# A layer of attention and routed experts: one hand-written order for all engines is replaced by a list-scheduled order per engine

## The chip, the cores and the metric

The kernel runs on one core of a Trainium2 chip. The metric is the device time of one launch in microseconds (us), the median of several runs. The five engines of the core (PE for matmuls, ACT, DVE, POOL, and SP, which issues DMAs) each work through their own instruction list in order and wait for each other on semaphores.

## The reference

```python
xn = layernorm(x)                                  # x: 8 x 512 x 128, float32
q, k, v = xn @ wq, (xn @ w_down) @ wk_up, (xn @ w_down) @ wv_up    # 16 heads of 8
q, k = rope(q), rope(k)
scores = einsum('bqhd,bkhd->bhqk', q, k) / sqrt(8)      # key page of 32 <= query page
s = (softmax(scores) @ v) @ wo
t = xn                                             # the experts see the normed tokens
logits = silu(t @ rw1 + rb1) @ rw2 + rb2           # 8 experts
w = softmax over the two largest logits of a token
eo = silu(t @ ew1[e] + eb1[e]) @ ew2[e] + eb2[e]   # hidden 256
g = silu(t + sum over the two experts of w * eo)
out = x + s * g
```

## The kernel before

Attention goes batch by batch (8) and in groups of four heads (4 a batch), so 32 groups; a group has maxima of the scores (PE, then a DVE reduction), the negated maxima put back into the queries' stack by PE, ACT and a DMA of SP, and three steps of transposed scores, exponentials and probabilities times values. All tokens are routed first: a norm, a router matmul and logits for each batch, then the top two and a place for each of the 8192 pairs of token and expert. POOL scatters the normed rows to those places with 64 indirect DMAs, the experts run over 39 tiles of 256 rows in 10 bursts of up to four tiles, and POOL gathers the results with 64 more.

One list of steps, `STEPS`, is written by hand and every engine walks that same list, each doing the steps it has a part in. All routing stands before the first scores, the scatter is one step, the loads of the first two bursts stand at the head of group 8, the bursts in groups 9 to 18, and the gathers of one batch each in groups 20 to 27. PSUM banks for the jobs are handed out round robin in the order of the list.

Of the kernel before, what the change touches and what calls it, by code (L numbers as in the profile page):

```python
# [45 lines left out]
ZERO = GH * T * 2  # L46
DVE_GROUPS = (0, 1)

# [5 lines left out]
def maximum(G, m):  # L54
    return [("max", G // NG, NM * (G % NG) + m)] if G < NG * B else []


def opening():

    seq = [("prep", 0, 0), ("stats", 0, 0), ("norm", 0, 0), ("x_cols", 0, 0), ("proj", 0, 0), ("proj", 0, 1),  # L60
           ("split", 0, 0), ("split", 0, 1)]
    seq += [("stack", 0, g) for g in range(NG)]
    seq += [("consts", 0, 0), ("router", 0, 0), ("stats", 1, 0)] + [("norm", b, 0) for b in range(1, B)]
    seq += [("x_cols", 1, 0), ("values", 0, 0), ("logits", 0, 0), ("heads", 0, 0)]
    for b in range(1, B):
        seq += ([("x_cols", b + 1, 0)] if b + 1 < B else []) + [("router", b, 0)] + maximum(0, b - 1)[:b <= NM]
        seq += [("logits", b, 0)]
    return seq + [("exp_table", 0, 0), ("negate", 0, 0), ("heads", 0, 1), ("neg_max", 0, 0)] + maximum(1, 0) + maximum(1, 1)


def fills(b, g):

    late, nxt = b >= 1, b + 1 < B
    seq = [[], [], []]
    if g == 0:
        seq[0] += ([("values", b, 0)] if late else []) + ([("x_cols", b + 1, 1)] if nxt else [])
        seq[1] += [("proj", b + 1, 0)] if nxt else []
        seq[1] += [("heads", b, 2)]
        seq[1] += [("out_rows", b - 1, 0), ("out_rows", b - 1, 1)] if late else []
        seq[2] += [("proj", b + 1, 1), ("split", b + 1, 0)] if nxt else []  # L80
    elif g == 1:
        seq[0] += [("split", b + 1, 1), ("stack", b + 1, 0)] if nxt else []
        seq[1] += [("heads", b, 3)]
    elif g == 2:
        seq[0] += [("out_cols", b - 1, 0)] if late else []
        seq[0] += [("heads", b + 1, 0)] if nxt else []
        seq[1] += [("stack", b + 1, 1)] if nxt else []
        seq[1] += [("project", b - 1, 0)] if late else []
    else:
        seq[0] += [("heads", b + 1, 1)] if nxt else []  # L90
        seq[1] += [("stack", b + 1, 2)] if nxt else []
    if g == 0 and late:
        seq[0] += [("stack", b, 3)]
    return seq


ROUTE = [("top", 0, n) for n in range(NTOP)] + [("gap", 0, 0), ("count", 0, 0), ("ranks", 0, 0), ("places", 0, 0),
                                                 ("scatter", 0, 0), ("weights", 0, 0)]
FIRST_BURST = 9
GATHER_FROM = FIRST_BURST + NBURST + 1  # L100
COMBINE_FROM = GATHER_FROM + 3


def window(b, g, route):

    w = NG * b + g
    nb, ng = (w + 1) // NG, (w + 1) % NG
    ahead = [maximum(w + 1, 2) + maximum(w + 1, 3), maximum(w + 1, 4) + maximum(w + 1, 5),
             maximum(w + 2, 0) + maximum(w + 2, 1)]
    burst = w - FIRST_BURST  # L110
    run = 0 <= burst < NBURST
    seq = []
    if burst == -1:
        seq += [("load", i, k) for i in (0, 1) for k in tiles_of(i)]
    if GATHER_FROM <= w < GATHER_FROM + B:
        seq.append(("gather", w - GATHER_FROM, 0))
    for k, fill in enumerate(fills(b, g)):
        n = 3 * g + k
        if k == 2 and run:
            seq.append(("slots_in", burst, 0))  # L120
        seq += [("scores", b, 2 * n)] + ahead[k][0:1] + [("scores", b, 2 * n + 1)] + ahead[k][1:2]
        if n >= 1:
            seq.append(("pv", b, n - 1))
        elif b >= 1:
            seq.append(("pv", b - 1, NSTEP - 1))
        if k == 1 and nb < B:
            seq.append(("negate", nb, ng))
        seq += fill
        for _ in range(4):
            if route:  # L130
                seq.append(route.pop(0))
        if k == 1 and nb < B:
            seq.append(("neg_max", nb, ng))
    if run:
        seq += [("silu_table", burst, 0), ("layer1", burst, 0), ("layer1", burst, 1), ("layer2", burst, 0),
                ("layer2", burst, 1), ("exp_table", burst + 1, 0), ("store_rows", burst, 0)]
        if burst + 2 < NBURST:
            seq += [("load", burst + 2, k) for k in tiles_of(burst + 2)]
    if 0 <= w - COMBINE_FROM < B:
        seq.append(("combine", w - COMBINE_FROM, 0))  # L140
    if b == B - 1 and g >= 2:
        seq += [("fetch", c, 0) for c in range(3 * g - 6, 3 * g - 3)]
    return seq


def program():

    seq, route = opening(), list(ROUTE)
    for b in range(B):
        for g in range(NG):  # L150
            seq += window(b, g, route)
    last = B - 1
    seq += [("combine", c, 0) for c in range(max(0, NG * B - COMBINE_FROM), B)]
    seq += [("end_table", 0, 0), ("fetch", B - 2, 0), ("pv", last, NSTEP - 1), ("gate", 0, 0), ("gate", 1, 0),
            ("out_rows", last, 0), ("out_rows", last, 1), ("gate", 2, 0), ("gate", 3, 0), ("result", 0, 0),
            ("out_cols", last, 0), ("gate", 4, 0), ("gate", 5, 0), ("result", 1, 0), ("result", 2, 0),
            ("project", last, 0), ("gate", 6, 0), ("gate", 7, 0), ("fetch", last, 0)]
    return seq + [("result", b, 0) for b in range(3, B)]


STEPS = program()
BANKS = {"x_cols": 1, "proj": 2, "values": 1, "router": 1, "logits": 1, "max": 2, "scores": 2, "neg_max": 1, "out_rows": 2,
         "out_cols": 1, "project": 1, "ranks": 2, "slots_in": 2, "layer1": 2, "layer2": 2}
JOBS = [s for s in STEPS if s[0] in BANKS]
JOB_AT = {s: j for j, s in enumerate(JOBS)}


def counts():

    seen, count = {}, {}  # L170
    for s in STEPS:
        assert s not in count, s
        seen[s[0]] = count[s] = seen.get(s[0], 0) + 1
    return count


def placement():

    at, holder, place, freed = 0, [None] * NBANK, {}, {}
    for s in JOBS:  # L180
        n = BANKS[s[0]]
        at = (at + at % n) % NBANK
        place[s] = slice(at, at + n)
        freed[s] = sorted({h for h in holder[at:at + n] if h}, key=JOB_AT.get)
        holder[at:at + n] = [s] * n
        at = (at + n) % NBANK
    return place, freed


COUNT = counts()  # L190
PLACE, FREED = placement()


def build(nc, x, wq, w_down, wk_up, wv_up, wo, rw1, rb1, rw2, rb2, ew1, eb1, ew2, eb2,
          cos_t, sin_t, ident_c, key_rows, query_rows, head_mask, rank_c, out):
    ctx = ExitStack()
    with ctx:
# [69 lines left out]
        y_out = work[:, BURST * HALVES * ROWS:].rearrange("p (k a d) -> p k a d", k=BURST, a=2)  # L267
        lg = work[:, 0:10 * BT * NE].rearrange("p (i t e) -> p i t e", i=10, t=BT)
# [87 lines left out]
        def _(sp):  # L356
# [64 lines left out]
            def project(b, _):  # L421
                sp.wait_ge(s_ready, b + 1)
                sp.dma_start(s_rows[b], s_sb[:].rearrange("p t e -> p (t e)")).then_inc(s_stored, 16)

            def fetch(b, _):

                if b == 0:
                    sp.wait_ge(y_ready, 2 * NBURST)
                    sp.wait_ge(heads_ready[NG - 1], GH * B)
                    sp.wait_ge(lo_ready, 2 * B)  # L430
                sp.wait_ge(s_stored, 16 * b + 16)
# [4 lines left out]
            def result(b, _):  # L436
# [3 lines left out]
            run({"stack": stack, "neg_max": maxima, "load": load, "store_rows": store_rows, "project": project,  # L440
                 "fetch": fetch, "result": result})
# [4 lines left out]
        def _(pe):  # L446
# [26 lines left out]
            def values(b, n):  # L473
                ps = take(pe, ("values", b, n))
                for t in range(TT):
                    last = mm(ps[:, 0, t * E:(t + 1) * E], x_col[:, b % 2, t * P:(t + 1) * P], w_v[:], start=True, stop=True)
                last.then_inc(slot_full, 1)

            def router(b, n):
# [4 lines left out]
                mm(ps[:, 0, :], w_in[:, 2, :], x_col[:, b % 2, :], start=True, stop=True).then_inc(slot_full, 1)  # L484
# [256 lines left out]
        def _(dve):  # L741
# [349 lines left out]
```

## Time and profile before

| | |
|---|---|
| median of 3 runs | 744.5 us (743.71 to 747.18) |
| profiled execution | 753.45 us, its span 751.6 us |
| PE busy | 530.5 us (71% of the span) |
| DVE busy | 387.7 us (52%) |
| ACT busy | 336.9 us (45%) |
| POOL busy | 135.1 us (18%) |
| mean granted TensorE clock | 0.841 of full speed |
| POOL waiting for the experts' rows before the gathers | 319.6 us |

An engine's busy time is the time in which it ran an instruction; waits and the issue of DMAs are not in it. The granted clock is the share of TensorE's full speed that the chip allowed. The shares are averages over stages that differ much, so stretches of the span are read below.

### The profile page before, as it was taken

To read this page: it belongs to the slowest core of one execution; us is meant where nothing else is said; L and a number is where in the kernel's file an instruction comes from. 1 tells how busy PE (TensorE), PEld (TensorE's weight loads), DVE (VectorE), ACT (ScalarE), POOL (GpSimd) and SP (SyncE) were. 2 spreads that over 40 slices of the span, in tenths; PEclk is the share of its full clock that TensorE was granted. 3 is DMA by queue.
4 is the path that set the end of the run, shared out by engine and by line. 5 is a ranking of instruction groups with operands and counts; after the bars stand their busy time and mean duration, and the time that the engine had idled before them with its cause. 6 is when DMAs were issued, how large, how long until landed. Compare 5 with 4: busy or idle time off the path is not lost.

```text
span 751.6 us, 9062 instructions
## 1 busy us (share of the span) xinstructions
PE 530.5 (71%) x3223; PEld 350.3 (47%) x3223; DVE 387.7 (52%) x696; ACT 336.9 (45%) x500; POOL 135.1 (18%) x141
## 2 busy tenths in 40 slices
PE   3158846030189889898989989898398875778782
PEld 1045523010055455666757766665254553444451
DVE  3713765110067667345564445554276656655646
ACT  1064513000045544666667756674155533334553
POOL 3200006777300000000000000003400044444400
PEclk9659868555589999899999999999598999768987
DMA  7770001211010226155534454422101111212147
GB/s 208 167 298 1 3 21 39 74 52 52 30 23 22 50 75 176 23 163 149 148 80 126 138 146 122 123 65 65 42 15 45 38 51 50 64 51 51 30 135 229
DMA packets 64388, 64.60 MB, mean 86 GB/s; under 512 B 11064, under 2 KB 48056, under 8 KB 64088
## 3 DMA queue, kind: packets, MB, share of 16 engines
q1 hardware_dynamic: 53616, 47.89, 23.6%
q0 software_dynamic: 4096, 8.40, 4.0%
q10 hardware_dynamic: 6632, 7.74, 3.3%
q8 instruction: 26, 0.43, 0.2%
q14 instruction: 18, 0.15, 0.1%
HBM read 32.27 MB, written 21.24 MB: 71 GB/s over the span
## 4 chain that ended last, share of the span: by engine, by line
PE 47%; DVE 20%; another core or an unknown queue 9%; issue 9%; ACT 8%; ACTq 3%; DMA 1%; POOL 1%; DVEq 0%; SPq 0%; POOLq 0%
DVE row_max L847 9%; PE ring L510 9%; PE wide L550 6%; PE ring L605 5%; PE ring L595 5%; PE ring L530 4%; ACT probs L705 4%; PE ring L470 3%; PE ring L533 3%; PE ring L518 3%; DVE k_head L841 2%; PE ring L534 2%; DVE o_cols L860 1%; ACT xn L660 1%
## 5 line engine op out<-in xcount | busy, mean ns | idle before, releaser
L847 DVE TENSOR_REDUCE row_max<-ring 128x4 f32<-128x512 f32 (+2 forms) x192 | 197.9, 1044 | 217.4 <-PE ring L510 110.9
L705 ACT ACTIVATE probs<-ring 128x768 f32<-128x768 f32 (+1 forms) x192 | 167.5, 883 | 176.9 <-PE ring L530 95.5
L510 PE MATMUL ring<-k_head,q_stack 108*128 108x256 f32 (+2 forms) x512 | 140.0, 382 | 54.2 <-issue 26.0
L1042 POOL DMA_INDIRECT pair_in<-y_rows,place x64 | 61.1, 955 | 451.3 <-DMA y_rows<-work 319.6
L510 PEld LDWEIGHTS ring<-k_head,q_stack 108*128 108x128 f32 x512 | 92.4, 223 | 86.8 <-ACT probs L705 49.4
L530 PE MATMUL ring<-q_stack,k_head 128*128 128x512 f32 (+1 forms) x256 | 89.3, 433 | 13.8 <-DVE row_max L847 9.4
L550 PE MATMUL wide<-probs,v_cols 128*32 128x512 f32 (+3 forms) x1024 | 98.0, 481 | 0.4 <-ACT probs L705 0.4
L1030 POOL DMA_INDIRECT slot_rows<-xn,place x64 | 61.9, 967 | 97.0 <-DVE place L950 77.8
L533 PE MATMUL ring<-q_stack,k_head 128*128 128x256 f32 x128 | 44.9, 366 | 34.8 <-issue 29.9
L530 PEld LDWEIGHTS ring<-q_stack,k_head 128*128 128x128 f32 x256 | 44.6, 206 | 47.4 <-issue 20.4
L684 ACT COPY rows<-ring 8x512 f32<-8x512 f32 x32 | 18.4, 575 | 106.1 <-PE ring L518 55.5
L518 PE MATMUL ring<-ident,neg_max 128*8 128x128 f32 x128 | 23.1, 312 | 56.3 <-DVE neg_max L853 30.5
L533 PEld LDWEIGHTS ring<-q_stack,k_head 128*128 128x128 f32 x128 | 30.1, 235 | 39.6 <-issue 33.0
L518 PEld LDWEIGHTS ring<-ident,neg_max 128*8 128x8 f32 x128 | 9.9, 92 | 77.0 <-DVE neg_max L853 42.7
L968 DVE TENSOR_TENSOR work<-ring,area 128x256 f32<-128x256 f32 x39 | 14.8, 420 | 55.6 <-PE ring L605 55.5
L694 ACT ACTIVATE k_head<-k_stack,hmask 128x512 fp32r<-128x512 f32 x64 | 40.7, 710 | 0.0
L550 PEld LDWEIGHTS wide<-probs,v_cols 128*32 128x32 f32 x1024 | 24.5, 113 | 33.6 <-issue 23.0
L534 PE MATMUL ring<-q_stack,k_head 128*128 128x256 f32 x128 | 39.8, 326 | 0.0
L605 PE MATMUL ring<-area,work 128*128 128x128 f32 x312 | 37.5, 278 | 0.8 <-ACT work L727 0.8
L605 PEld LDWEIGHTS ring<-area,work 128*128 128x128 f32 x312 | 35.6, 192 | 4.2 <-ACT work L727 4.2
L727 ACT ACTIVATE work<-ring,area 128x256 f32<-128x256 f32 x78 | 30.5, 476 | 15.1 <-PE ring L595 15.1
L595 PE MATMUL ring<-slots_t,area 128*128 128x256 f32 x156 | 36.1, 384 | 0.0
(120 smaller groups left out, 547.5 us busy)
## 6 DMA issues: line engine op xcount, KB each, us to landing
area<-w_pack SPq DMA_DIRECT2D x39, 321.0 KB, 3.5
area<-slot_rows SPq DMA_DIRECT2D x39, 128.0 KB, 4.0
y_rows<-work SPq DMA_DIRECT2D x39, 128.0 KB, 2.0
k_stack<-roped_hi SPq DMA_DIRECT2D x64, 64.0 KB
q_stack<-roped_hi SPq DMA_DIRECT2D x64, 64.0 KB
slot_rows<-probs ACTq DMA_DIRECT2D x2, 2048.0 KB, 13.3
k_stack<-roped_lo SPq DMA_DIRECT2D x32, 64.0 KB
q_stack<-roped_lo SPq DMA_DIRECT2D x32, 64.0 KB
```

The lines of the kernel that those rows point to most:

```text
L510: last = mm(ps[:, at // T, at % T:at % T + width], q_stack[0:MAX0, g, i * P:(i + 1) * P], k_head[0:MAX0, GH * g + r, 0:width], start=True, ...
L518: last = turned(ps[0:MAX_SLOT, 0, i * P:(i + 1) * P], neg_max[:, g, i, :], ident[:])
L530: last = mm(ps[:, r, j * P:T], k_head[:, h, j * P:(j + 1) * P], q_stack[:, g, j * P:T], start=True, stop=True)
L533: mm(ps[:, r, 0:2 * P], k_head[:, h, 3 * P:T], q_stack[:, g, 2 * P:T], start=True, stop=True)
L534: last = mm(ps[:, r, 2 * P:T], k_head[:, h, 2 * P:3 * P], q_stack[:, g, 2 * P:T], start=True, stop=True)
L550: last = mm(wide[g % 2][32 * r:32 * r + 32, dst:T], v_cols[:, tile, GH * g + r, :], probs[:, n % 2, r, src:src + T - dst], start=(tile == ...
L595: last = mm(ps[:, c % 2, f * ROWS:(f + 1) * ROWS], w_ring[:, BURST * (burst % 2) + c, f * P:(f + 1) * P], slots_t[:, c * ROWS:(c + 1) * RO ...
L605: last = mm(ps[:, c % 2, a * E:(a + 1) * E], hidden[:, c, f, a * P:(a + 1) * P], w_ring[:, BURST * (burst % 2) + c, HID + f * E:HID + (f + ...
L705: activation(probs[:, n % 2, 2 * half:2 * half + 2, lo:T], ps[:, :, lo:T], ACT.Exp, scale=SCALE).then_inc(exp_done, 1)
L847: reduce(row_max[:, g, i, heads[0]:heads[-1] + 1], ps[:, :, 0:(i + 1) * P], AX, ALU.max).then_inc(max_done, 1)
L1030: G.indirect_dma_start(slot_rows, bass.IndirectOffsetOnAxis(ap=place[:, which, t:t + 1], axis=0), xn[:, t, :], None).then_inc(scattered, 16)
L1042: G.indirect_dma_start(pair_in[:, b % 2, which, t * E:(t + 1) * E], None, y_rows, bass.IndirectOffsetOnAxis(ap=place[:, which, at:at + 1], ...
```

## The change

The one list is gone. `agenda()` names each engine's part of each step with a place (in groups of heads, counted from the first scores), an estimated cost and what it comes after; `program()` simulates the five engines, lets each take the step that can begin first among the next 16 of its own list (a step's distance in the list counts 0.1 us each), and so makes an order for each engine. PSUM banks are handed out in pairs, as the simulation frees them, with at most three jobs waiting for ACT and two for DVE.

- Maxima stand 1.46 groups ahead of their scores, the negated rows 0.78; heads 1.73.
- Norms, router and logits of batches 1 to 7 are placed within group 0 and the start of group 1, the top two at group 1.97; the statistics come in three parts. The routing's transposed tokens have a buffer of their own.
- Scatter and gather are cut into 22 chunks of three indirect DMAs; a chunk waits until a named step of probabilities times values is done, one chunk per step, from group 3 for the scatter and group 23 for the gather.
- Bursts are one group apart from group 11.41 on, the loads of a burst at the burst's place.
- The packing of the experts' weights and the zeroing of the slots are single steps, spread over the first groups; the zeros come from another buffer.
- Gates and results of six batches come before the end of the attention.

```diff
-FIRST_BURST = 9
-GATHER_FROM = FIRST_BURST + NBURST + 1
-COMBINE_FROM = GATHER_FROM + 3
+AT = dict(proj=(-0.34, -0.02, 0.42, 1.53, 2.06, 0.31), router=(0.29, 0.09), heads=-1.73, max=-1.46, max_step=0.06, neg=-0.78, pv=0.65,
+          stats=-0.2, route=1.97, scatter=3, burst=(11.41, 1), load=-0.07, gather=23)
+LOOK, DRIFT = 16, 0.1
+HELD = {"act": 3, "dve": 2}
...
+    def job(place, step, cost, drain, drain_cost, *after, drain_after=()):
+        add(place, "pe", step, cost, *after)
+        add(place, drain, step, drain_cost, (("pe", step), 0.2), *drain_after)
...
+            for m, (i, heads) in enumerate(MAXIMA):
+                job(at + AT["max"] + AT["max_step"] * m, ("max", b, NM * g + m), len(heads) * max(2, i + 1) * P / 2200 + 0.06,
+                    "dve", len(heads) * (i + 1) * P / 960 + 0.17, ((engine, ("heads", b, g)), 0.1))
...
+    for i in range(NBURST):
+        at, tiles = AT["burst"][0] + AT["burst"][1] * i, tiles_of(i)
+        for k in tiles:
+            add(at - AT["load"] + 0.1 * (k % BURST), "sp", ("load", i, k), 1.3, (("pool", ("scatter", NCHUNK - 1, 0)), 2.5),
+                *([(("pe", ("layer2", i - 2, 1)), 0.2)] if i >= 2 else []))
...
+    while any(left.values()):
+        picks = [c for c in map(candidate, ENGINES) if c]
+        _, t, e, step = min(picks, key=lambda c: c[1])
+        left[e].remove(step)
+        order[e].append(step)
+        free[e] = done[e, step] = t + spec[e, step][0]
...
-        def run(do):
-            for kind, b, n in STEPS:
-                if kind in do:
-                    do[kind](b, n)
+        def walk(engine, do):
+            for kind, b, n in ORDER[engine]:
+                do[kind](b, n)
...
+            def scatter(c, n):
+
+                if c == 0:
+                    pool.wait_ge(place_ready, 1)
+                    pool.wait_ge(zeroed, 16 * NZERO)
+                    pool.wait_ge(xn_ready, B)
+                pool.wait_ge(pv_done, 3 * AT["scatter"] + c + 1)
+                for t, which in (divmod(k, 2) for k in chunk_of(c)):
+                    G.indirect_dma_start(slot_rows, bass.IndirectOffsetOnAxis(ap=place[:, which, t:t + 1], axis=0),
+                                         xn[:, t, :], None).then_inc(scattered, 16)
```

## Rows read from the trace of the kernel before

**Rows 1.** Stretches: from:to, length, busy us (instructions) of each engine, clock, DMA share, GB/s.
```profile
100.00:150.00 50.00, 18.08 (x98) 11.93 (x98) 20.91 (x54) 10.42 (x14) 26.16 (x27) 0.64 0.18 51
150.00:200.00 50.00, 6.83 (x26) 3.82 (x26) 2.80 (x4) 1.52 (x3) 35.75 (x38) 0.50 0.16 50
...
300.00:400.00 100.00, 91.64 (x601) 65.71 (x600) 52.62 (x84) 66.71 (x103) 0.00 (x0) 0.97 0.44 117
...
600.00:650.00 50.00, 36.52 (x220) 21.99 (x219) 32.82 (x61) 20.48 (x28) 20.23 (x22) 0.90 0.19 51
650.00:700.00 50.00, 37.45 (x215) 23.45 (x213) 28.70 (x57) 19.02 (x25) 18.21 (x20) 0.76 0.19 49
```

**Rows 2.** Chain that ended last, within 0 to 100 us: start, duration, engine, tile, line.
```profile
39.35 10.78 ACT xn L660 x28
...
79.73 1.22 PE ring L530 x2
```

**Rows 3.** ACT's exponentials (L705) alone: busy us and count in a stretch.
```profile
250.00:300.00 50.00, 18.79 (x22) 0.94 0.38 105
```

More of the change, by code:

```diff
@@ L45 @@
 B2, B1 = HID + HALVES * E, HID + HALVES * E + E
-ZERO = GH * T * 2
+ZERO = 4 * TT * E
 DVE_GROUPS = (0, 1)
+CHUNK = 3
+NCHUNK = -(-2 * BT // CHUNK)
+EARLY = 6
+NPACK, NZERO = 6, 5
+ROUTED = (0, 1, 4, B)
+BANKS = {"x_cols": 1, "proj": 2, "values": 1, "router": 1, "logits": 1, "max": 2, "scores": 2, "neg_max": 1, "out_rows": 2,
+         "out_cols": 1, "project": 1, "ranks": 2, "slots_in": 2, "layer1": 2, "layer2": 2}
+ENGINES = ("pe", "act", "dve", "sp", "pool")
+AT = dict(proj=(-0.34, -0.02, 0.42, 1.53, 2.06, 0.31), router=(0.29, 0.09), heads=-1.73, max=-1.46, max_step=0.06, neg=-0.78, pv=0.65,
+          stats=-0.2, route=1.97, scatter=3, burst=(11.41, 1), load=-0.07, gather=23)
@@ L50, in tiles_of @@
+LOOK, DRIFT = 16, 0.1
+HELD = {"act": 3, "dve": 2}
 def tiles_of(burst):
     return range(BURST * burst, min(NTILE, BURST * burst + BURST))
[L54 to L68, printed above, removed]
@@ L71, in fills @@
[L71 to L94, printed above, removed]
@@ L97 @@
-ROUTE = [("top", 0, n) for n in range(NTOP)] + [("gap", 0, 0), ("count", 0, 0), ("ranks", 0, 0), ("places", 0, 0),
-                                                 ("scatter", 0, 0), ("weights", 0, 0)]
-FIRST_BURST = 9
-GATHER_FROM = FIRST_BURST + NBURST + 1
-COMBINE_FROM = GATHER_FROM + 3
[L104 to L143, printed above, removed]
@@ L146, in program @@
-def program():
[L148 to L158, printed above, removed]
@@ L161, with chunk_of @@
[L161 to L165, printed above, removed]
-def counts():
[L170 to L173, printed above, removed]
-    return count
[L177 to L187, printed above, removed]
+def chunk_of(c):
+    return range(CHUNK * c, min(2 * BT, CHUNK * c + CHUNK))
@@ new lines, in last_chunk, with group_of, pv_at, agenda @@
+def last_chunk(b):
+    return (2 * TT * b + 2 * TT - 1) // CHUNK
+def group_of(b):
+    return max(k for k, lo in enumerate(ROUTED) if lo <= b)
+def pv_at(n):
+    return ("pe", ("pv", *divmod(min(n, NSTEP * B - 1), NSTEP)))
+def agenda():
+    todo = []
+    def add(place, engine, step, cost, *after):
+        todo.append((place, len(todo), engine, step, cost, after))
+    def job(place, step, cost, drain, drain_cost, *after, drain_after=()):
+        add(place, "pe", step, cost, *after)
+        add(place, drain, step, drain_cost, (("pe", step), 0.2), *drain_after)
+    def chunk(kind, place, first, c, *after):
+        add(place, "pool", (kind, c, 0), 1.27 * len(chunk_of(c)), (pv_at(first + c), 0.2), *after)
+    add(-2, "pe", ("prep", 0, 0), 7.2)
+    add(-2, "dve", ("norm", 0, 0), 7.3)
+    add(-1.95, "dve", ("prep", 0, 0), 1.4, (("pe", ("prep", 0, 0)), 0.1))
+    add(-2, "act", ("prep", 0, 0), 7.6)
+    add(-1.87, "dve", ("consts", 0, 0), 1.8, (("dve", ("split", 0, 1)), 0))
+    for k, lo in enumerate(ROUTED[1:-1]):
+        cols = TT * (ROUTED[k + 2] - lo)
+        add(AT["stats"] + 0.01 * k, "dve", ("stats", lo, 0), 0.2 * cols + 1.3, (("dve", ("split", 0, 1)), 0))
+        add(AT["stats"] + 0.01 * k, "pool", ("stats", lo, 0), 0.17 * cols + 0.5, (("dve", ("stats", lo, 0)), 0.1))
+    for k in range(NZERO):
+        add(0.1 + 0.2 * k, "act", ("zero", k, 0), 0.7)
+    for k in range(NPACK):
+        add((-1.89, -1.88)[k] if k < HALVES else 0.8 * k - 0.4, "act", ("pack", k, 0), (6.0, 4.0)[k] if k < HALVES else 1.3)
+    for b in range(B):
+        w0, before = NG * b, NSTEP * b - 1
+        routing = -1.9 if b == 0 else AT["router"][0] + AT["router"][1] * b
+        xn = ("act", ("norm", b, 0)) if b else ("dve", ("norm", 0, 0))
+        if b:
+            add(routing - 0.01, "act", ("norm", b, 0), 1.55, (("pool", ("stats", ROUTED[group_of(b)], 0)), 0.1))
+        job(routing, ("x_cols", b, 0), 0.5, "act", 0.62, (xn, 0.1),
+            *([(("pe", ("router", b - 1, 0)), 0)] if b >= 2 else []))
+        r_at = routing + 0.01 if b else -0.95
+        job(r_at, ("router", b, 0), 0.95, "act", 0.7, (("act", ("x_cols", b, 0)), 0.1),
+            *([(("pe", ("logits", b - 2, 0)), 0)] if b >= 2 else []))
+        job(r_at + 0.01, ("logits", b, 0), 0.9, "dve", 0.2, (("act", ("router", b, 0)), 0.1))
+        first = [w0 - NG + p for p in AT["proj"]] if b else (0, -1.89, -1.89, -1.88, -1.88, -1.86)
+        if b:
+            job(first[0], ("x_cols", b, 1), 0.5, "act", 0.62, (xn, 0.1),
+                *([(("pe", ("values", b - 2, 0)), 0)] if b >= 2 else []))
+        x_t = ("act", ("x_cols", b, 1 if b else 0))
+        for which in range(2):
+            job(first[1 + which], ("proj", b, which), 1.9, "dve", 1.24, (x_t, 0.1), (("dve", ("prep", 0, 0)), 0.1),
+                *([(("pe", ("proj", b, 0)), 0)] if which else []),
+                drain_after=[(("dve", ("split", b - 1, which)), 0)] if b else [(("dve", ("prep", 0, 0)), 0)])
+        for which in range(2):
+            add(first[3 + which], "dve", ("split", b, which), 1.85, (("dve", ("proj", b, which)), 0.05),
+                *([(("dve", ("split", b, 0)), 0)] if which else []),
+                *([(("sp", ("stack", b - 1, g)), 2.0) for g in range(NG)] if b and not which else []))
+        job(w0 - 0.2, ("values", b, 0), 0.95, "dve", 0.7, (x_t, 0.1), *([(pv_at(before), 0.2)] if b else []))
+        for g in range(NG):
+            at, used = w0 + g, [(pv_at(NSTEP * (b - 1) + 3 * g + 2), 0.2)] if b else []
+            engine = "dve" if g in DVE_GROUPS else "act"
+            add(first[5] + (g if b else 0.01 * g), "sp", ("stack", b, g), 3.8, (("dve", ("split", b, 1)), 0.1), *used)
+            add(at + AT["heads"] if b or g > 1 else -1.8 + 0.02 * g, engine, ("heads", b, g), 1.9 if engine == "dve" else 2.6,
+                (("sp", ("stack", b, g)), 2.0), *used, *([(("dve", ("consts", 0, 0)), 0.1)] if b == 0 else []))
+            for m, (i, heads) in enumerate(MAXIMA):
+                job(at + AT["max"] + AT["max_step"] * m, ("max", b, NM * g + m), len(heads) * max(2, i + 1) * P / 2200 + 0.06,
+                    "dve", len(heads) * (i + 1) * P / 960 + 0.17, ((engine, ("heads", b, g)), 0.1))
+            add(at + AT["neg"], "dve", ("negate", b, g), 0.37, (("dve", ("max", b, NM * g + NM - 1)), 0.05))
+            job(at + AT["neg"] + 0.01, ("neg_max", b, g), 0.5, "act", 0.59, (("dve", ("negate", b, g)), 0.1))
+            add(at + AT["neg"] + 0.02, "sp", ("neg", b, g), 0.65, (("act", ("neg_max", b, g)), 0.1))
+            for j in range(3):
+                n = 3 * g + j
+                for half in range(2):
+                    job(at + j / 3 + 0.08 * half, ("scores", b, 2 * n + half), 0.41 if j == 1 else 0.53, "act",
+                        0.82 if j else 1.03, (("sp", ("neg", b, g)), 2.0),
+                        *([(("act", ("exp_table", 0, 0)), 0)] if b == n == 0 else []),
+                        drain_after=[(pv_at(NSTEP * b + n - 2), 0.2)] if NSTEP * b + n >= 2 else ())
+                add(at + j / 3 + AT["pv"], "pe", ("pv", b, n), (0.95, 0.75, 0.9)[j], (("act", ("scores", b, 2 * n + 1)), 0.1),
+                    *([(("dve", ("values", b, 0)), 0.1)] if n == 0 else []),
+                    *([(("dve", ("o_copy", *divmod(w0 + g - 2, NG))), 0.1)] if j == 0 and w0 + g >= 2 else []))
+            add(at + 2 / 3 + AT["pv"] + 0.02, "dve", ("o_copy", b, g), 0.7, (("pe", ("pv", b, 3 * g + 2)), 0.2),
+                *([(("dve", ("out_rows", b - 1, 1)), 0)] if b else []))
+        for half in range(2):
+            job(w0 + NG + 0.4 + 0.02 * half, ("out_rows", b, half), 0.95, "dve", 0.8, (("dve", ("o_copy", b, NG - 1)), 0.1))
+        job(w0 + NG + 0.8, ("out_cols", b, 0), 0.5, "act", 0.62, (("dve", ("out_rows", b, 1)), 0.1))
+        job(w0 + NG + 1.1, ("project", b, 0), 0.95, "act", 0.62, (("act", ("out_cols", b, 0)), 0.1))
+        add(w0 + NG + 1.15, "sp", ("s_out", b, 0), 0.65, (("act", ("project", b, 0)), 0.1))
+    add(-0.3, "act", ("exp_table", 0, 0), 1.3, *[(("act", ("router", b, 0)), 0) for b in range(B)])
+    at, prev = AT["route"], [(("dve", ("logits", b, 0)), 0.05) for b in range(B)]
+    for n in range(NTOP):
+        add(at + 0.03 * n, "dve", ("top", 0, n), 0.45, *prev)
+        prev = [(("dve", ("top", 0, n)), 0.06)]
+    add(at + 0.4, "dve", ("count", 0, 0), 4.5, *prev)
+    job(at + 0.41, ("ranks", 0, 0), 1.3, "dve", 3.0, (("dve", ("count", 0, 0)), 0.1),
+        drain_after=[(("act", ("zero", NZERO - 1, 0)), 8)])
+    add(at + 0.42, "dve", ("places", 0, 0), 3.6, (("dve", ("ranks", 0, 0)), 0.1))
+    add(at + 2.0, "dve", ("gap", 0, 0), 0.2, *prev)
+    add(at + 2.1, "act", ("gap", 0, 0), 0.3, (("dve", ("gap", 0, 0)), 0.1))
+    add(at + 2.3, "dve", ("weights", 0, 0), 0.3, (("act", ("gap", 0, 0)), 0.1))
+    for c in range(NCHUNK):
+        chunk("scatter", AT["scatter"] + c / 3, 3 * AT["scatter"], c, *([(("dve", ("places", 0, 0)), 0.1)] if c == 0 else []))
+        chunk("gather", AT["gather"] + c / 3, 3 * AT["gather"], c,
+              *([(("sp", ("store_rows", NBURST - 1, 0)), 2.5)] if c == 0 else []),
+              *[(("dve", ("combine", b - 2, 0)), 0.1) for b in range(2, B) if 2 * TT * b in chunk_of(c)])
+    for i in range(NBURST):
[3 more added lines that the diff above has]
+                *([(("pe", ("layer2", i - 2, 1)), 0.2)] if i >= 2 else []))
+        job(at, ("slots_in", i, 0), 0.22 * len(tiles) + 0.05, "act", 0.22 * len(tiles) + 0.17,
+            *[(("sp", ("load", i, k)), 3.5) for k in tiles])
+        add(at + 0.01, "act", ("silu_table", i, 0), 1.3, (("act", ("slots_in", i, 0)), 0))
+        for q in range(2):
+            n = len([k for k in tiles if k % BURST // 2 == q])
+            job(at + 0.02 + 0.01 * q, ("layer1", i, q), 0.95 * n, "act", 0.96 * n, (("act", ("slots_in", i, 0)), 0.1),
+                drain_after=[(("act", ("silu_table", i, 0)), 0)])
+        add(at + 0.05, "act", ("exp_table", i + 1, 0), 1.3, (("act", ("layer1", i, 1)), 0))
+        for q in range(2):
+            n = len([k for k in tiles if k % BURST // 2 == q])
+            job(at + 0.06 + 0.01 * q, ("layer2", i, q), 0.95 * n, "dve", 0.43 * n, (("act", ("layer1", i, q)), 0.1),
+                drain_after=[(("sp", ("store_rows", i - 1, 0)), 2.0)] if i else ())
+        add(at + 0.2, "sp", ("store_rows", i, 0), 0.65 * len(tiles), (("dve", ("layer2", i, 1)), 0.1))
+    end = NG * B
+    add(end - 0.8, "act", ("silu_table", NBURST, 0), 1.3, *[(("dve", ("combine", b, 0)), 0) for b in range(EARLY)])
+    add(end - 0.7, "act", ("exp_table", NBURST + 1, 0), 1.3, *[(("act", ("gate", b, 0)), 0) for b in range(EARLY)])
+    add(end + 1, "act", ("end_table", 0, 0), 1.3, (("act", ("scores", B - 1, NEXP - 1)), 0))
+    for b in range(B):
+        add(AT["gather"] + last_chunk(b) / 3 + 0.7, "dve", ("combine", b, 0), 2.4, (("pool", ("gather", last_chunk(b), 0)), 2.2),
+            (("dve", ("weights", 0, 0)), 0))
+        add(end - 0.75 + 0.01 * b if b < EARLY else end + 1.1, "act", ("gate", b, 0), 0.7, (("dve", ("combine", b, 0)), 0.1),
+            (("act", ("silu_table", NBURST, 0) if b < EARLY else ("end_table", 0, 0)), 0))
+        free = [(("dve", ("split", B - 1, 1)), 0.1)] if b < NG else [
+            (("dve" if g in DVE_GROUPS else "act", ("heads", B - 1, g)), 0.1) for g in range(NG)]
+        add(end - 1 + 0.02 * b if b < B - 1 else end + 1.3, "sp", ("fetch", b, 0), 1.3, (("sp", ("s_out", b, 0)), 2.0),
+            (("dve", ("layer2", NBURST - 1, 1)), 0.1), *free)
+        add(end + 0.5 + 0.05 * b, "dve", ("result", b, 0), 1.5, (("act", ("gate", b, 0)), 0.1), (("sp", ("fetch", b, 0)), 2.5))
+        add(end + 0.55 + 0.05 * b, "sp", ("result", b, 0), 0.65, (("dve", ("result", b, 0)), 0.1))
+    return sorted(todo, key=lambda t: t[:2])
@@ new lines, in program, with candidate @@
+def program():
+    todo = agenda()
+    spec = {(engine, step): (cost, after) for _, _, engine, step, cost, after in todo}
+    assert len(spec) == len(todo)
+    left = {e: [step for _, _, engine, step, _, _ in todo if engine == e] for e in ENGINES}
+    drain = {step: e for e, step in spec if step[0] in BANKS and e != "pe"}
+    pairs, holder, held = [0.0] * (NBANK // 2), [None] * (NBANK // 2), {}
+    order, place, freed = {e: [] for e in ENGINES}, {}, {}
+    free, done, silu = dict.fromkeys(ENGINES, 0.0), {}, None
+    def candidate(e):
+        best, kinds = None, set()
+        for i, step in enumerate(left[e][:LOOK if e != "pool" else 1]):
+            if step[0] in kinds:
+                continue
+            kinds.add(step[0])
+            if e == "act" and silu is not None and step[0] not in ("layer1", "gate", "exp_table"):
+                continue
+            after = spec[e, step][1]
+            if any(task not in done for task, _ in after):
+                continue
+            t = max([free[e]] + [done[task] + lag for task, lag in after])
+            if e == "pe" and step in drain:
+                open_at = [p for p in pairs if p is not None]
+                if not open_at or sum(r == drain[step] for r in held.values()) >= HELD[drain[step]]:
+                    continue
+                t = max(t, min(open_at))
+            if best is None or t + DRIFT * i < best[0]:
+                best = (t + DRIFT * i, t, e, step)
+        return best
+    while any(left.values()):
+        picks = [c for c in map(candidate, ENGINES) if c]
+        assert picks, {e: left[e][:3] for e in ENGINES}
+        _, t, e, step = min(picks, key=lambda c: c[1])
+        left[e].remove(step)
+        order[e].append(step)
+        free[e] = done[e, step] = t + spec[e, step][0]
+        if e == "act":
+            silu = step if step[0] == "silu_table" else None if step[0] == "exp_table" else silu
+        if e == "pe" and step in drain:
+            k = min((p, i) for i, p in enumerate(pairs) if p is not None)[1]
+            pairs[k], held[step] = None, drain[step]
+            place[step], freed[step], holder[k] = slice(2 * k, 2 * k + BANKS[step[0]]), holder[k], step
+        elif step in held and e == held[step]:
+            pairs[place[step].start // 2] = free[e] + 0.15
+            del held[step]
+    return order, place, freed, done
@@ L190 @@
+ORDER, PLACE, FREED, DONE = program()
+JOB_AT = {s: j for j, s in enumerate(s for s in ORDER["pe"] if s[0] in BANKS)}
+def counts():
+    count = {}
+    for steps in ORDER.values():
+        seen = {}
+        for s in steps:
+            seen[s[0]] = seen.get(s[0], 0) + 1
+            assert count.setdefault(s, seen[s[0]]) == seen[s[0]] or s[0] not in BANKS, s
+    return count
 COUNT = counts()
-PLACE, FREED = placement()
 def build(nc, x, wq, w_down, wk_up, wv_up, wo, rw1, rb1, rw2, rb2, ew1, eb1, ew2, eb2,
@@ L267, in build @@
         y_out = work[:, BURST * HALVES * ROWS:].rearrange("p (k a d) -> p k a d", k=BURST, a=2)
+        x_route = work[:, 10 * BT * NE:10 * BT * NE + T]
         lg = work[:, 0:10 * BT * NE].rearrange("p (i t e) -> p i t e", i=10, t=BT)
@@ L333, in take @@
         def take(pe, step):
-            for prev in FREED[step]:
+            prev = FREED[step]
+            if prev:
                 pe.wait_ge(done_of[prev[0]], COUNT[prev])
@@ L428, in fetch @@
                     sp.wait_ge(y_ready, 2 * NBURST)
-                    sp.wait_ge(heads_ready[NG - 1], GH * B)
                     sp.wait_ge(lo_ready, 2 * B)
+                elif b == NG:
+                    for g in range(NG):
+                        sp.wait_ge(heads_ready[g], GH * B)
                 sp.wait_ge(s_stored, 16 * b + 16)
@@ L438, in result @@
                 sp.dma_start(out[b].rearrange("(t p) e -> p t e", p=P), s_all[:, TT * b:TT * b + TT, :]).then_inc(stored, 16)
-            run({"stack": stack, "neg_max": maxima, "load": load, "store_rows": store_rows, "project": project,
-                 "fetch": fetch, "result": result})
+            walk("sp", {"stack": stack, "neg": maxima, "load": load, "store_rows": store_rows, "s_out": s_out,
+                        "fetch": fetch, "result": result})
             sp.wait_ge(stored, 16 * B)
@@ L699, in scores @@
                 lo = (0, P, P)[n % 3]
-                if b == 0 and e == 0:
-                    act.wait_ge(zeroed, 16 * -(-(NTILE * ROWS // P * E) // ZERO))
                 if NSTEP * b + n >= 2:
@@ L778, in row_stats @@
             def row_stats(first, n):
-                lo, hi = (TT, BT) if first else (0, TT)
+                lo, hi = (TT * b for b in ROUTED[group_of(first):group_of(first) + 2])
                 if first:
@@ L924, in ranks @@
             def ranks(b, n):
+                dve.wait_ge(zeroed, 16 * NZERO)
                 ps = wait_full(dve, ("ranks", b, n))
@@ L1010, in _ @@
                    allow_small_or_imprecise_dtypes=True)
-            G.memset(v_cols[:], 0.0).then_inc(prep_pool, 1)
-            G.memset(probs[:], 0.0).then_inc(prep_pool, 1)
             def row_stats(first, n):
-                pool.wait_ge(var_ready, first + 1)
+                pool.wait_ge(var_ready, group_of(first) + 1)
                 pool.wait_ge(prep_dve, 1)
-                cut = slice(TT, BT) if first else slice(0, TT)
+                lo, hi = (TT * b for b in ROUTED[group_of(first):group_of(first) + 2])
@@ L1018, in row_stats @@
+                cut = slice(lo, hi)
                 G.tensor_tensor(rstd[:, cut], var_eps[:, cut], half_exp[:, cut], ALU.pow).then_inc(rstd_ready, 1)
                 if first:
-                    pool.wait_ge(rstd_ready, 2)
+                    pool.wait_ge(rstd_ready, group_of(first) + 1)
                     G.tensor_tensor(shift[:, cut], mean_neg[:, cut], rstd[:, cut], ALU.mult).then_inc(shift_ready, 1)
-            def scatter(b, n):
-                pool.wait_ge(place_ready, 1)
-                pool.wait_ge(zeroed, 16 * -(-(NTILE * ROWS // P * E) // ZERO))
-                pool.wait_ge(xn_ready, B)
-                for t in range(BT):
-                    for which in range(2):
-                        G.indirect_dma_start(slot_rows, bass.IndirectOffsetOnAxis(ap=place[:, which, t:t + 1], axis=0),
-                                             xn[:, t, :], None).then_inc(scattered, 16)
@@ new lines, in gather @@
+            def gather(c, n):
+                if c == 0:
+                    pool.wait_ge(y_stored, 16 * NTILE)
+                pool.wait_ge(pv_done, min(3 * AT["gather"] + c, NSTEP * B - 1) + 1)
+                for k in chunk_of(c):
+                    at, which = divmod(k, 2)
+                    b, t = divmod(at, TT)
+                    if k % (2 * TT) == 0 and b >= 2:
+                        pool.wait_ge(mixed, b - 1)
+                    G.indirect_dma_start(pair_in[:, b % 2, which, t * E:(t + 1) * E], None, y_rows,
+                                         bass.IndirectOffsetOnAxis(ap=place[:, which, at:at + 1],
+                                                                   axis=0)).then_inc(pairs_in[b % 2], 16)
@@ L1050 @@
+            row_stats(0, 0)
+            G.memset(v_cols[:], 0.0).then_inc(prep_pool, 1)
+            G.memset(pair_in[:], 0.0).then_inc(prep_pool, 1)
+            walk("pool", {"stats": row_stats, "scatter": scatter, "gather": gather})
 _INS = ["L0_attn_x", "L0_attn_wq", "L0_attn_w_down", "L0_attn_wk_up", "L0_attn_wv_up", "L0_attn_wo",
```

98 lines of the change are left out of this document (45 added, 53 removed).

## The prediction

> Where nothing holds it up the kernel is bound by TensorE: from 300 to 400 us PE is busy 91.6 of 100 us at a granted clock of 0.97 [rows 1]. The change touches the stretches where it is held up. From 100 to 200 us PE is busy 24.9 us, mostly at the lower clock, while POOL issues the scatter [rows 1]: the loads of the first bursts stand in SP's one list behind the scatter and ahead of the stack and the negated rows of later groups, so the attention stops until the scatter has landed. In the new order the scatter is spread over seven groups and the loads come after it. At 0.64 and 0.50 of full speed those 24.9 us are about 15 us of work; at the busy share of 300 to 400 us they need about 17, and some of DVE's routing chain remains, so I take off 75 us.
>
> The first scores come at 79.7 us, behind the norms of all batches and seven routers [rows 2]. I expect them at about 42 us, but roughly 20 us of router work moves into the groups: 18 us off. From 600 to 700 us PE is busy 74.0 of 100 us beside the gathers [rows 1]; at 92% that work takes 80, and a part of the same is to be had from 500 to 600 and at the end: 32 us off. I give back 10 us for estimated costs that the fixed orders have wrong and for POOL working beside DVE. The sum is 744.5 - 75 - 18 - 32 + 10 = 629.5. As a cross-check, 22 exponentials in 50 us [rows 3] make a group without experts 13.6 us, and nothing in the new order shortens that.
>
> The strongest way to the other side: the orders are fixed from estimates, and if one engine's next step comes late (a load in SP's list, a PSUM pair held for DVE), all queues behind it stand still group after group; 4 us in each of 32 groups would eat the whole gain and end at about 760 us.
>
> I predict 629 us, 8 times in 10 between 598 and 672; faster by over 0.5% with 0.94, within 0.5% 0.02, slower 0.04.

## The result and the profile after

| | before | after |
|---|---|---|
| median of 4 runs | 745.84 us (743.71 to 749.76) | 580.04 us (577.15 to 582.93) |
| ratio | | 0.7772, 95% interval 0.772 to 0.7825 |
| profiled execution, its span | 753.45 us, 751.6 us | 579.71 us, 577.9 us |
| PE busy | 530.5 us (71%) | 493.6 us (85%) |
| DVE busy | 387.7 us (52%) | 386.9 us (67%) |
| ACT busy | 336.9 us (45%) | 332.7 us (58%) |
| mean granted TensorE clock | 0.841 | 0.94 |

DVE and ACT did the same work. PE's idle time fell from 221.1 us (751.6 - 530.5) to 84.3 us (577.9 - 493.6), and the same 3223 matmuls took 36.9 us less, at a granted clock of 0.94 instead of 0.841.

Stretches of the changed kernel that answer to [rows 1] (from:to, length, busy us and instructions of PE, weight loads, DVE, ACT and POOL, then clock, DMA share, GB/s):

```profile
100.00:150.00 50.00, 41.67 (x265) 26.28 (x264) 35.53 (x54) 24.41 (x34) 23.72 (x24) 0.93 0.23 61
150.00:200.00 50.00, 43.46 (x279) 25.96 (x280) 33.75 (x51) 25.65 (x35) 27.12 (x28) 0.90 0.23 62
300.00:400.00 100.00, 98.72 (x694) 73.45 (x693) 55.42 (x88) 74.11 (x118) 0.00 (x0) 1.00 0.52 143
450.00:500.00 50.00, 42.31 (x282) 26.26 (x282) 39.43 (x71) 24.23 (x33) 29.62 (x32) 0.97 0.41 114
500.00:550.00 50.00, 40.08 (x254) 24.12 (x256) 38.67 (x77) 32.18 (x46) 27.99 (x30) 0.90 0.36 98
```

From 100 to 200 us POOL issues scatters here too, yet PE is busy 85.1 us of 100 where it was 24.9. From 300 to 400 us, the stretch of the bursts, PE went from 91.6 us at a clock of 0.97 to 98.7 us at 1.00.

The chain that ended last, in the changed kernel around its first scores (start, duration, engine, tile, line), answers to [rows 2]:

```profile
60.73 1.55 ACT xn L764 x4
...
76.05 0.95 PE ring L590 x8
77.01 0.58 PE ring L630 x2
77.59 0.02 issue
77.61 1.95 ACT probs L807 x2
```

The first scores (line 630) come at 77.0 us, hardly sooner than the 79.7 us of before: the last logits (line 590) still stand in front of them. ACT's exponentials alone, in three groups without a burst, answer to [rows 3]:

```profile
424.30:456.60 32.30, 15.27 (x19) 1.00 0.24 60
```

That is 10.2 us for the six exponentials of a group, against 13.6 us before.

Each group ends with DVE's copy of its output, so the starts of those 32 copies divide the span at the same outputs in every kernel; routing, maxima, scatter and gathers can lie in other stretches. Times in us, read off the traces; the last five columns are those of the changed kernel and of the experiments below:

| stretch | before | after | late bursts | paced, old list | changed, not paced | short lead | list order |
|---|---|---|---|---|---|---|---|
| start to copy of group 0 | 103.1 | 85.7 | 104.8 | 104.8 | 83.4 | 90.3 | 95.1 |
| groups 1 and 2 | 109.7 | 26.3 | 109.6 | 38.8 | 25.8 | 28.2 | 32.8 |
| groups 3 to 8 | 87.4 | 87.2 | 87.0 | 106.5 | 146.7 | 80.1 | 92.3 |
| groups 9 to 20 (all bursts of before and after) | 262.5 | 225.2 | 252.3 | 253.1 | 219.3 | 240.5 | 248.3 |
| groups 21 to 31 | 170.1 | 136.1 | 185.4 | 176.8 | 178.4 | 148.6 | 147.4 |
| rest | 18.8 | 17.4 | 18.6 | 18.8 | 17.4 | 17.0 | 18.4 |

The gain of 173.7 us between the two spans is 17.4 before the first copy, 83.4 in groups 1 and 2, 37.3 in groups 9 to 20, 34.0 in groups 21 to 31 and 1.6 in the rest and groups 3 to 8. (The medians differ by less, 165.8 us: the profiled execution of before took 7.6 us more than its median.)

### The profile page after: what moved, and what is told of

Its sections match the earlier page's. It is cut to its first block, busy times and chain, and to the rows that moved or that the text cites. A ratio compares the mean times of both kernels' runs of the same rounds, so it can differ in the third digit from the quotient of the medians.

```text
span 577.9 us, 9046 instructions
## 1 busy us (share of the span) xinstructions
PE 493.6 (85%) x3223; PEld 327.5 (57%) x3223; DVE 386.9 (67%) x704; ACT 332.7 (58%) x504; POOL 135.9 (24%) x143
## 4 chain that ended last, share of the span: by engine, by line
PE 65%; DVE 8%; ACT 7%; issue 7%; SPq 5%; DMA 4%; another core or an unknown queue 3%; POOL 1%; ACTq 0%; POOLq 0%; DVEq 0%
PE ring L610 14%; PE wide L650 12%; PE ring L630 10%; PE ring L695 5%; PE ring L705 5%; DVE row_max L946 4%; ACT probs L807 4%; PE ring L569 4%; PE ring L633 2%; PE ring L618 2%; PE ring L662 2%; PE ring L634 2%; PE ring L676 1%; SPq L487 1%
## 5 line engine op out<-in xcount | busy, mean ns | idle before, releaser
L807 ACT ACTIVATE probs<-ring 128x768 f32<-128x768 f32 (+1 forms) x192 | 163.8, 879 | 145.6 <-PE ring L630 57.2
L610 PE MATMUL ring<-k_head,q_stack 108*128 108x256 f32 (+2 forms) x512 | 128.0, 371 | 30.2 <-issue 17.3
L610 PEld LDWEIGHTS ring<-k_head,q_stack 108*128 108x128 f32 x512 | 79.5, 204 | 75.9 <-issue 37.3
L630 PE MATMUL ring<-q_stack,k_head 128*128 128x512 f32 (+1 forms) x256 | 84.6, 432 | 13.8 <-ACT probs L807 6.2
L650 PE MATMUL wide<-probs,v_cols 128*32 128x512 f32 (+3 forms) x1024 | 93.1, 461 | 1.2 <-ACT probs L807 1.2
L1129 POOL DMA_INDIRECT slot_rows<-xn,place x64 | 62.9, 983 | 100.5 <-PE wide L650 80.1
L630 PEld LDWEIGHTS ring<-q_stack,k_head 128*128 128x128 f32 x256 | 43.5, 202 | 40.4 <-issue 22.0
L633 PE MATMUL ring<-q_stack,k_head 128*128 128x256 f32 x128 | 36.5, 308 | 3.5 <-ACT probs L807 2.1
L705 PE MATMUL ring<-area,work 128*128 128x128 f32 x312 | 36.6, 275 | 0.0
L705 PEld LDWEIGHTS ring<-area,work 128*128 128x128 f32 x312 | 35.7, 192 | 1.2 <-ACT work L829 1.2
L940 DVE TENSOR_SCALAR k_head<-k_stack,hmask 128x512 fp32r<-128x512 f32 x64 | 27.1, 485 | 13.8 <-DMA k_stack<-roped_lo 13.6
L633 PEld LDWEIGHTS ring<-q_stack,k_head 128*128 128x128 f32 x128 | 24.0, 188 | 18.9 <-issue 7.6
L695 PEld LDWEIGHTS ring<-slots_t,area 128*128 128x128 f32 x156 | 29.1, 190 | 9.4 <-ACT slots_t L823 4.5
L634 PE MATMUL ring<-q_stack,k_head 128*128 128x256 f32 x128 | 33.1, 281 | 0.0
L569 PE MATMUL ring<-x_col,w_att 128*128 128x512 f32 x64 | 32.4, 634 | 0.7 <-ACT x_col L770 0.7
```

The source lines that it names most:

```text
L569: last = mm(ps[:, term, :], w_att[:, 2 * which + term, :], x_col[:, b % 2, :], start=True, stop=True)
L610: last = mm(ps[:, at // T, at % T:at % T + width], q_stack[0:MAX0, g, i * P:(i + 1) * P], k_head[0:MAX0, GH * g + r, 0:width], start=True, ...
L630: last = mm(ps[:, r, j * P:T], k_head[:, h, j * P:(j + 1) * P], q_stack[:, g, j * P:T], start=True, stop=True)
L633: mm(ps[:, r, 0:2 * P], k_head[:, h, 3 * P:T], q_stack[:, g, 2 * P:T], start=True, stop=True)
L634: last = mm(ps[:, r, 2 * P:T], k_head[:, h, 2 * P:3 * P], q_stack[:, g, 2 * P:T], start=True, stop=True)
L650: last = mm(wide[g % 2][32 * r:32 * r + 32, dst:T], v_cols[:, tile, GH * g + r, :], probs[:, n % 2, r, src:src + T - dst], start=(tile == ...
```

## What held the kernel up before, in the two traces

The hole of before lies in groups 1 and 2, although the loads that the prediction blames stand at the head of group 8. These lines of the kernel before (start, duration, engine, line, operation, tile; in brackets the idle time ahead of it and what ended it) show its beginning:

```profile
127.31 1.02 ACT L705 ACTIVATE probs<-ring 128x1024 f32<-128x1024 f32 x1 [0.40 <-PE ring L530]
...
128.29 0.62 PE L530 MATMUL ring<-q_stack,k_head 128*128 128x384 f32 x2
...
129.70 0.62 PE L530 MATMUL ring<-q_stack,k_head 128*128 128x384 f32 x2 [0.32 <-DVE row_max L847]
130.10 0.96 POOL L1030 DMA_INDIRECT slot_rows<-xn,place  x1 [0.30 <-issue]
131.37 0.96 POOL L1030 DMA_INDIRECT slot_rows<-xn,place  x1 [0.30 <-issue]
...
143.52 0.69 DVE L860 COPY o_cols<-wide 128x512 f32<-128x512 f32 x1 [13.88 <-remote]
...
149.32 0.81 ACT L705 ACTIVATE probs<-ring 128x768 f32<-128x768 f32 x1 [20.98 <-remote]
...
150.18 1.22 PE L510 MATMUL ring<-k_head,q_stack 108*128 108x512 f32 x2 [19.87 <-issue]
...
154.17 1.23 DVE L847 TENSOR_REDUCE row_max<-ring 128x2 f32<-128x1024 f32 x1 [8.18 <-remote]
...
159.82 0.81 ACT L705 ACTIVATE probs<-ring 128x768 f32<-128x768 f32 x1 [9.69 <-remote]
...
164.67 1.23 DVE L847 TENSOR_REDUCE row_max<-ring 128x2 f32<-128x1024 f32 x1 [9.28 <-remote]
...
166.14 0.17 DVE L853 SCALAR_TENSOR_TENSOR neg_max<-row_max,neg_max 128x16 fp32r<-128x16 f32 x1
...
166.37 1.02 PE L518 MATMUL ring<-ident,neg_max 128*8 128x128 f32 x4 [13.10 <-issue]
```

PE's scores of 128.29 us are done at 128.9 us, and the exponentials that need them start at 149.3; those of 129.70 us are done at 130.3, and their exponentials start at 159.8. Up to 149.3 us POOL issues one indirect DMA every 1.26 us, and the only other work is DVE's copy at 143.5 us with four multiplications and six of SP's DMAs behind it. "Remote" means that no instruction ending just then explains the release. The trace's record of semaphores does: four increments in a row of the semaphore that PE raises after each job arrive at 149.24, 154.15, 159.74 and 164.65 us, for jobs that had ended at 128.9, 129.4, 130.3 and 151.4 us, and ACT or DVE goes on within 0.09 us of each (149.32, 154.17, 159.82, 164.67). The ends of matmuls are modelled in a profile, but PE works in order and had begun the job behind the third at 150.18 us, 9.6 us before the third one's increment. So the work was done, and the news of it was late, while POOL went on issuing.

The news of the other engines was not late. Not every increment stands in the record, but of those between 116 and 198 us that do, the 17 of ACT and DVE all come within 0.02 us of the end of their work, and PE goes on behind them at once: at 150.18 us behind exponentials that ended at 150.13, and at 166.37 us behind negated maxima that ended at 166.31.

The releases put down to "remote" in the whole kernel before (engine, tile, line; us in total, times, longest):

```profile
DVE row_max L847 <- remote: 94.4, 11, 39.9
ACT probs L705 <- remote: 53.3, 7, 21.0
DVE o_cols L860 <- remote: 13.9, 1, 13.9
ACT rows L684 <- remote: 8.0, 1, 8.0
```

and those of ACT and DVE in the changed kernel, whose POOL stops every three DMAs until a step of the attention is done:

```profile
ACT probs L807 <- remote: 18.5, 4, 5.6
DVE row_max L946 <- remote: 7.8, 4, 3.3
...
DVE o_cols L957 <- remote: 1.7, 3, 0.7
```

## The experiments

Three theories. A: a run of indirect DMAs on POOL holds up the semaphores of all other engines, and the change wins by breaking the runs. B, the prediction's: SP's loads wait for the scatter in front of everything behind them. C: the order of the engines' lists carries the gain.

**Late bursts.** The kernel before with one number changed, so that the loads come after the scatter.

```diff
-FIRST_BURST = 9
+FIRST_BURST = 11
```

> The kernel before with the bursts, the loads ahead of them, the gathers and the combines two groups later (first burst in group 11 instead of 9), nothing else; POOL still issues its 64 scatters in one run and its gathers in runs of eight. Theory A (a run of indirect DMAs on POOL holds up the semaphores of all other engines while it lasts; the list order is not to blame): the hole of 83 us in groups 1 and 2 stays, the time is 735 to 755 us. Theory B, the one of the prediction (SP's loads wait for the scatter in front of everything behind them): the loads now come after the scatter, the hole closes and the time is 665 to 690 us. Theory C (the gain is the order of the engines' lists): 735 to 755 us, as A; the next kernel tells the two apart.

Measured: 764.87 us (759.54 to 768.69) against 753.5 us of before measured beside it, ratio 1.0183 (1.0131 to 1.0234), above the ranges of all three theories. Groups 1 and 2 took 109.6 us as before, so B falls. The 15.3 us lost in groups 21 to 31, where the gathers now come later, are more than the 10.2 us won in groups 9 to 20.

**Paced, old list.** The same, with POOL's waits of the changed kernel.

```diff
-FIRST_BURST = 9
+FIRST_BURST = 11
...
             def scatter(b, n):
...
+                        if (2 * t + which) % 3 == 0:
+                            pool.wait_ge(pv_done, 3 * 2 + (2 * t + which) // 3 + 1)
...
             def gather(b, n):
...
+                        if (2 * at + which) % 3 == 0:
+                            pool.wait_ge(pv_done, 3 * GATHER_FROM + (2 * at + which) // 3 + 1)
```

> The kernel before with the bursts two groups later, as the kernel of the same call that does this alone, and with POOL's scatters and gathers paced as in the changed kernel: before each third indirect DMA POOL waits for the next step of probabilities times values, from group 2 for the scatter and group 22 for the gather. The one hand-written list stays. Theory A (a run of indirect DMAs on POOL holds up the others): the 83 us of groups 1 and 2 go, some 15 us of the gathers' stretch as well, about 15 us come back in groups 2 to 9, beside which the scatter now runs: 640 to 680 us. Theory B (SP's loads behind the scatter): the same as the kernel with the late bursts alone, within 10 us. Theory C (the order of the lists): 730 to 755 us.

Measured: 700.34 us (698.92 to 704.6), ratio to before 0.9319 (0.9265 to 0.9373); against the late bursts alone, 764.87 us, 64.5 us less. It is right between the theories: the pacing alone is worth far more than C allows and less than A forecast. Groups 1 and 2 fell from 109.6 to 38.8 us, 19.5 us came back in groups 3 to 8, beside the scatter, and 8.6 us were won in groups 21 to 31.

**Changed, not paced.** The changed kernel without POOL's two waits.

```diff
-                pool.wait_ge(pv_done, 3 * AT["scatter"] + c + 1)
...
-                pool.wait_ge(pv_done, min(3 * AT["gather"] + c, NSTEP * B - 1) + 1)
```

> The changed kernel without POOL's two waits for a step of probabilities times values, so that the 64 scatters go out in one run as soon as the places are known, and the gathers in runs that only the pair buffers hold up; all orders stay. Theory A (a run of indirect DMAs on POOL holds up the others): a hole of some 65 us opens again after about 130 us and some 20 us are lost in the gathers' stretch: 640 to 680 us. Theories B and C (the order of the lists carries the gain): 575 to 595 us.

Measured: 672.97 us (670.17 to 673.37), ratio to before 0.8934 (0.8891 to 0.8978), as A forecast for the waits. Against the changed kernel the loss lies where POOL issues: 59.5 us in groups 3 to 8 and 42.3 us in groups 21 to 31. The stretch of the scatter in it (columns as in the windows above):

```profile
110.00:150.00 40.00, 4.51 (x18) 3.00 (x16) 0.00 (x0) 5.22 (x8) 30.24 (x33) 0.54 0.18 55
150.00:195.00 45.00, 12.12 (x52) 5.99 (x53) 8.66 (x13) 3.12 (x5) 21.65 (x23) 0.54 0.11 34
```

PE is busy 16.6 us of 85, and the releases by "remote" are back:

```profile
DVE row_max L946 <- remote: 108.3, 7, 46.6
ACT probs L807 <- remote: 77.7, 7, 39.5
```

Without the pacing, then, the hole is back, and still the kernel is 10.7% faster than before. Both parts are needed for the measured gain:

| | POOL in runs | POOL paced by threes |
|---|---|---|
| hand-written list (late bursts) | 764.87 us | 700.34 us |
| the rest of the change, with the simulated orders | 672.97 us | 580.04 us |

Pacing takes 64.5 us off one row and 92.9 us off the other, the rest of the change 91.9 and 120.3 us off the columns (medians of two sets of runs, in which the kernel before took 753.5 and 745.84 us). That rest is more than the orders: the places of the steps, the spread routing, PSUM banks handed out in pairs and a buffer more come with them, and the paced old list starts its scatter and gathers one group sooner. What in it does it? Two more runs, the pacing kept.

**Short lead.**

```diff
-AT = dict(proj=(-0.34, -0.02, 0.42, 1.53, 2.06, 0.31), router=(0.29, 0.09), heads=-1.73, max=-1.46, max_step=0.06, neg=-0.78, pv=0.65,
+AT = dict(proj=(-0.34, -0.02, 0.42, 1.53, 2.06, 0.31), router=(0.29, 0.09), heads=-1.3, max=-1.0, max_step=0.06, neg=-0.45, pv=0.65,
```

> The changed kernel with the maxima 1.0 groups ahead of their scores instead of 1.46, the negated rows 0.45 instead of 0.78 and the heads 1.3 instead of 1.73; pacing, costs and the choice of the orders as they are. It asks what of the part that pacing does not explain (the paced kernel with the hand-written list took 700.3 us, the changed one 580.0) comes from the lead. Theory L (the lead of maxima and negated rows takes DVE's chain off PE's path: in the kernel before PE stood 56.3 us in front of the transposes of the negated maxima, in the changed one 1.4): 610 to 650 us, and that wait comes back with some tens of us. Theory S (each engine takes the step that can begin first, whatever the lead): 575 to 597 us.

Measured: 607.13 us (605.47 to 608.88), ratio to before 0.8146 (0.8107 to 0.8184), where the changed kernel has 0.7772. L and S are both missed, L by 3 us. The lead is worth 4.8% (0.8146 / 0.7772), but not by the wait that L named: PE waits in front of the transposes 4.7 us, not some tens. The loss shows one step later. PE's first scores of a group, the changed kernel's line before that of the short lead (busy, mean ns, then idle before and what ended it):

```profile
L630 PE MATMUL ring<-q_stack,k_head 128*128 128x512 f32 x128 | 46.3, 474 | 6.9 <-issue 2.9 <-ACT probs L807 1.6 <-DMA q_stack<-rows 1.5
```

```profile
L630 PE MATMUL ring<-q_stack,k_head 128*128 128x512 f32 x128 | 44.6, 453 | 14.3 <-DMA q_stack<-rows 7.5 <-DVE row_max L946 2.0 <-DVE rope_t L917 1.8
```

The wait for SP's DMA of the negated rows grew from 1.5 to 7.5 us, and ACT's idle time in front of the exponentials (line 807) from 145.6 to 169.7 us, 133.1 us of it now put down to these scores (57.2 before). The time is lost in groups 9 to 31, 27.8 us; how much of it is the wait for the DMA is not shown.

**List order.**

```diff
-LOOK, DRIFT = 16, 0.1
+LOOK, DRIFT = 16, 2
```

> The changed kernel with a step's distance in its engine's list counted as 2 us instead of 0.1 us, so that an engine leaves the order of the agenda's places only for a step that begins much earlier; the leads, the pacing and the costs stay. Theory S (each engine takes the step that can begin first): 630 to 690 us, towards the 700.3 us of the hand-written list with paced indirect DMAs. Theory L (the lead of maxima and negated rows carries the gain, and it stays here): 575 to 600 us.

Measured: 635.45 us (634.11 to 639.16), ratio to before 0.853 (0.8482 to 0.8577), 9.8% over the changed kernel's 0.7772, as S forecast. All stretches but the rest at the end lose over 5 us, the bursts' stretch most, 23.1 us. PE there:

```profile
220.00:400.00 180.00, 159.10 (x1055) 114.74 (x1053) 95.96 (x154) 108.31 (x172) 12.75 (x13) 0.93 0.48 132
```

It is 88% busy at a clock of 0.93, where the changed kernel has 175.6 of the same 180 us at 1.00. This line holds 13 of the scatter's DMAs as well, since the kernel is behind by then.

## Why the prediction was wrong

The forecast was a faster kernel, 629 us within 598 to 672; the time was 580.04 us against 745.84 us, below the range. The direction was right, the gain was 166 us and not 116, and three steps failed: the reasons given for the hole and for the opening, and, the largest in us, the floor taken for the stretch of the bursts.

The main cause of the measured gain is shown in two parts, each by taking it away. First, the new kernel stops POOL after every three indirect DMAs until the attention has gone a step further; with those waits deleted and all else kept it took 673.0 us, and with only such waits put into the old kernel (bursts two groups later) that went from 764.9 to 700.3 us. Second, the rest of the change, above all an order for each engine in which the step that can begin first goes first: with POOL paced by threes in both, the old single list took 700.3 us and the new kernel 580.0. When the choice was held near to the order of the agenda, the new kernel took 635.5 us, and with heads, maxima and negated rows less far ahead of their scores 607.1 us; how the rest divides among spread routing, PSUM banks in pairs and separate orders as such is not shown.

- **The hole from 100 to 200 us: the size held, the reason fell.** The prediction took off 75 us because SP's loads of the first bursts were said to block the list behind them until the scatter landed. Groups 1 to 8 together gave 83.6 us; the 75 came from the busy time of the stretch and did not depend on the reason. But the loads stand in group 8 and the hole in groups 1 and 2, and with bursts and loads two groups later these still took 109.6 us; and SP did not stand behind the scatter, as it issued six DMAs in the middle of it (143.5 to 147.8 us). In its place: while POOL issued its 64 scatters in one run, semaphore increments of PE arrived late, so that exponentials whose scores were done at 130.3 us began at 159.8 us. The new orders alone do not cure it; without POOL's waits PE was busy 16.6 us of 85 in the scatter.
- **The opening: the size held by luck, the reason fell.** First scores were forecast at about 42 us; they came at 77.0, after 79.7, as the agenda makes the exponentials' table wait for all eight routers and the scores for the table. The 17.4 us that were won before the first group's output (18 were forecast) come after that: 8.7 us instead of 23.4 from the first scores to the copy of group 0. In the old list nine maxima (9.2 us of DVE) and a projection of the next batch stood in that stretch, in the new order one maximum (1.2 us). The routers that were to make room for the first scores stayed in front of them, and the 20 us that they were to cost in the groups did not come: two misses that cancel.
- **The end: the direction held, the size was too small.** 32 us were taken off for the stretch from 500 us on. From the copy of group 17, at 497.1 us before, to the end the gain is 42.6 us. Pacing has its part: without it groups 21 to 31 take 178.4 us instead of 136.1. So has the place of the first sixteen gathers, which in the old list came at 516.6 to 536.6 us, in group 19, where ACT stood still for 12.7 us; with bursts and gathers two groups later and nothing else changed, groups 9 to 20 took 252.3 us instead of 262.5.
- **The bursts and the floor: the missing term.** The prediction took PE's 91.6% from 300 to 400 us for the state in which nothing holds the kernel up, said of a group without experts that nothing in the new order shortens it, and gave 10 us back for wrong estimates and for POOL beside DVE, a cost that no run shows by itself. Groups 9 to 17, where it put nothing, gave 30.1 us, and a group without a burst went from 13.6 to 10.2 us. The 91.6% at a clock of 0.97 still had waits in it: with the new orders PE was busy 98.7% at 1.00, and with the choice held near to the agenda's order 88% at 0.93 from 220 to 400 us. These 30.1 us and the 10 make up 40 of the miss of 49 us; the end gave another 10.6 more than was taken off.
- **The way to the other side** (a fixed order that stalls all queues again and again) did not come about: with 4 us of it in each of 32 groups the time would have been near 760 us, and no group kind lost.

## What to carry to other kernels

Before a hole is put down to a queue, look at whether the work that ends it was long done. Here releases that no instruction explained, with ACT and DVE both late and POOL issuing throughout, came from increments of PE that arrived late during long runs of indirect DMAs, and short chunks tied to the progress of the main work cured most of it. A stretch with its bounding engine 92% busy is not a floor; ask of each of its waits whether another order of the lists would hide it, and price the busy share and the granted clock together. The new orders, with what came with them, and the pacing of POOL were worth more together than apart here (92.9 us for the pacing in the new orders, 64.5 us in the old list).

## What was not expected of the hardware

While POOL issued a run of indirect DMAs, PE's semaphore increments arrived late, by 29 us for the scores done at 130.3 us, though nothing in that stretch waits for those DMAs, and increments of ACT and DVE were not late: in the kernel before, with 64 of them one every 1.26 us, PE was busy 6.1 us of the 68 us from 130 to 198 us at a granted clock of 0.53, and the same happened with sixteen gathers:

```profile
526.14 0.73 PE L530 MATMUL ring<-q_stack,k_head 128*128 128x512 f32 x2
...
535.63 0.95 POOL L1042 DMA_INDIRECT pair_in<-y_rows,place  x1 [0.30 <-issue]
539.02 1.94 ACT L705 ACTIVATE probs<-ring 128x1024 f32<-128x1024 f32 x2 [12.71 <-remote]
```

Scores that were done at 526.9 us released ACT at 539.0, 2.4 us after POOL had issued the last of these gathers. The Trainium skill, in "SBUF — State Buffer", section "Who interferes with whom", has DVE and GpSimd share a pair of ports that one of them locks, while PE and ACT never wait for a port. The trace agrees in so far as ACT's wait was not for a port: it stood still 20.98 us, and what it lacked was the increment of a semaphore.

What in an indirect DMA delays PE's increments (its issue on POOL, the number of rows, the bytes, or the DMA's own increments at its end), and why PE's alone, was not tried and stays open.
